# Several re-orderings in a four-stage kernel: shared expert units, delta-rule output scaling on GpSimd, deferred output in the selection stage

### What does this kernel compute?

```python
x = x + mixer(layernorm(x))      # gated scan over chunks, then an MLP
x = x + experts(layernorm(x))    # 8 routed experts (top 2) and one shared
x = x + delta(layernorm(x))      # gated delta rule, below
x = x + select(layernorm(x))     # attention among the best half of the tokens

# experts: the shared part
shared = swiglu((xt @ sw1 + sb1) * (xt @ sw3 + sb3)) @ sw2 + sb2

# delta: q, k, v = silu(causal 4-tap convolution of projections); q, k = l2norm(q), l2norm(k)
state = a * (state - b * (state k) k^T) + b * v k^T        # per token and head
o_t = state q_t
out = out * rsqrt(mean(out * out) + 1e-5) * o_norm_w * silu(x @ Wg)
out = out @ Wo

# select: the 256 tokens of the highest gate
o = softmax(q k^T / sqrt(dh)) v @ Wo
out = zeros.at[idx].set(o * gate[idx])
```

### Which lines change?

In the experts stage five units of the shared expert (2, 2 and 1 between the routing steps) stand in each of the eight batches; the 24 that remain follow the routing, as 24 did before. A batch's down products are issued after the next batch's second unit. The blank stores are cut into shares, one behind each input load.

In the delta stage GpSimd multiplies the outputs by their scales and gates. The inverse roots of the output squares and of the key squares are computed by one chain over 64 columns instead of two over 32. ScalarE makes the first two key copies ahead of the second pair of diagonals, applies the two query activations earlier among the convolution steps, and the projection of the next batch's last key moves ahead of the query Gram products. Convolution 4 of the next batch moves from the end of one step to the start of the next.

In the selection stage a batch's first scores and the next transposes are issued among the preceding batch's output products, and its spreading in two halves in the next step.

Experts, SyncE and TensorE (ScalarE and VectorE follow the same order):

```diff
+        FILL = (2, 2, 1)
+        FILLED = sum(FILL)
-            for n in range(NB):
-                sp.dma_start(xs_d[n * BLK:(n + 1) * BLK, 0:DEST], blank[:, :]).then_inc(zeroed, 16)
+            def clear_blocks(n0, n1):
+                for n in range(n0, n1):
+                    sp.dma_start(xs_d[n * BLK:(n + 1) * BLK, 0:DEST], blank[:, :]).then_inc(zeroed, 16)
+            share = NB // (BATCH - 1)
+            clear_blocks(0, share)
...
                 sp.dma_start(xin[:, b % 2, :, :], tok(x_in, b)).then_inc(x_loaded[b % 2], 16)
+                clear_blocks((b - 1) * share, b * share if b < BATCH - 1 else NB)
...
             for b in range(BATCH):
+                u = b * FILLED
                 hidden(b)
-                if b >= LAG:
-                    up(b - LAG, 0, 3)
-                logits(b)
-                if b >= LAG:
-                    up(b - LAG, 3, 6)
+                if b == 0:
+                    logits(b)
+                    units(u, u + FILL[0] + FILL[1])
+                else:
+                    units(u, u + FILL[0])
+                    logits(b)
+                    units(u + FILL[0], u + FILL[0] + FILL[1])
                 turn(b)
-                if b >= LAG:
-                    up(b - LAG, 6, NU)
+                units(u + FILL[0] + FILL[1], u + FILLED)
                 bias2(b)
-                if b >= LAG:
-                    down(b - LAG)
...
-            for i in range(BATCH - LAG, BATCH):
-                up(i, 0, NU)
-                down(i)
+            units(BATCH * FILLED, SHARED_U)
+            down(BATCH - 1)
```

Delta rule, TensorE:

```diff
                     m.then_inc(s["vtp"], 1)
-                pe.wait_ge(s["act"], b * CONV + CONV)
+                for n in range(EARLY + 4, V0):
+                    next_key(b, n)
+                pe.wait_ge(s["act"], b * SHIFT + SHIFT)
+                pe.wait_ge(s["qact"], b * TURN + TURN)
...
                 m.then_inc(s["nqt"], 1)
-                for n in range(EARLY + 4, V0):
-                    next_key(b, n)
```

Delta rule, ScalarE:

```diff
                     squares(2), squares(3)
+                    k_out(0), k_out(1)
                     diagonals(1)
-                    for c in range(NC):
-                        k_out(c)
+                    k_out(2), k_out(3)
...
-                    for n in range(13, SHIFT):
-                        step(n, SHIFT - 1)
-                    for n in range(SHIFT, CONV):
-                        query_silu(n)
+                    step(13, SHIFT - 1), step(14, SHIFT - 1), step(15, SHIFT - 1)
+                    query_silu(SHIFT)
+                    step(16, SHIFT - 1)
+                    query_silu(SHIFT + 1)
+                    step(17, SHIFT - 1)
```

Delta rule, GpSimd:

```diff
+            def scale_outputs(pb):
+                pool.wait_ge(s["onm"], pb + 1)
+                for t in range(TT):
+                    pool.tensor_tensor(o[:, t, :, :], o[:, t, :, :], orr[:, t, :].unsqueeze(2).broadcast_to([P, H, V]), ALU.mult)\
+                        .then_inc(s["ogm"], 1)
+                for t in range(TT):
+                    pool.wait_ge(s["ogm"], pb * TT + t + 1)
+                    m = pool.tensor_tensor(o[:, t, :, :], o[:, t, :, :], gate[:, t, :].rearrange("p (h v) -> p h v", v=V), ALU.mult)
+                m.then_inc(s["yf"], 1)
...
                 pool.memset(Xc, 0.0).then_inc(s["xz"], 1)
+                if b:
+                    scale_outputs(b - 1)
```

Delta rule, VectorE:

```diff
-                    cD(rsqrt(dve, cD, orr, om, ot))
-                    cD(dve.tensor_tensor(orr, orr, rq, ALU.mult))
-                    for t in range(TT):
-                        cD(dve.tensor_tensor(o[:, t, :, :], o[:, t, :, :], over_v(orr[:, t, :]), ALU.mult), wait=(t == TT - 1))
-                    for t in range(TT):
-                        m = dve.tensor_tensor(o[:, t, :, :], o[:, t, :, :], gate[:, t, :].rearrange("p (h v) -> p h v", v=V), ALU.mult)
-                    m.then_inc(s["yf"], 1)
...
+                def inverse_roots(first_slot, slots):
+                    part = lambda n: th[:, 1, (n + first_slot) * Q:(n + first_slot + slots) * Q]
+                    cE.start(0 if first else pb + 1)
+                    cE(rsqrt(dve, cE, part(8), part(6), part(10)))
+                    cE.end()
...
+                    else:
+                        output_squares()
+                        key_squares()
+                        inverse_roots(0, 2)
+                        output_scales()
```

Selection, TensorE (VectorE's last multiply-add follows its two halves):

```diff
+            def first_scores(a, half):
+                if half == 0:
+                    pe.wait_ge(s["kT"], 2 * a + 2)
+                    if a:
+                        pe.wait_ge(s["on"], a)
+                elif a:
+                    pe.wait_ge(s["oT"], a)
+                    pe.wait_ge(s["o2"], a)
+                score_half(a, 0, half)
...
             for a, b in steps:
-                if a is not None:
-                    scores(a, 0)
-                if b is not None:
+                if a is None:
                     turn_h(b)
-                if a is not None:
+                else:
+                    if a:
+                        spread_back(a - 1, 0)
                     max_rows(a, 0)
...
-                    scores(a, 1), max_rows(a, 1), scores_turned(a, 1), values(a, 0), scores(a, 2)
+                    scores(a, 1)
+                    if a:
+                        spread_back(a - 1, 1)
+                    max_rows(a, 1), scores_turned(a, 1), values(a, 0), scores(a, 2)
...
-                    turn_out(a), project_out(a), spread_back(a)
+                    turn_out(a)
+                if b is not None:
+                    first_scores(b, 0)
+                if a is not None:
+                    project_out(a)
+                if b is not None:
+                    if b + 1 < BATCH:
+                        turn_h(b + 1)
+                    first_scores(b, 1)
+            spread_back(BATCH - 1, 0), spread_back(BATCH - 1, 1)
```

More of the change, by code:

```diff
@@ L697, in bias2, with units @@
                 m.then_inc(b2_ready, 1)
[L699 to L704, removed]
-                    c, part = n // 2, n % 2
-                    u = i * NU + n
+            def units(first, last):
+                for u in range(first, last):
+                    i, n = u // NU, u % NU
+                    c, part = n // 2, n % 2
+                    if u == 0:
+                        pe.wait_ge(ws_loaded, 64)
+                    if n == 0:
+                        pe.wait_ge(xT_ready, i + 1)
+                    if n == 2 and i:
+                        down(i - 1)
                     if u >= 2:
@@ L859, in sig, with units @@
                 act.activation(gs[:, 0:SEQ], gm[:, 0:SEQ], ACT.Sigmoid, scale=ALPHA).then_inc(sg_ready, 1)
[L861 to L865, removed]
+            def units(first, last):
+                for u in range(first, last):
+                    i, n = u // NU, u % NU
+                    if u == 0:
+                        act.wait_ge(ws_loaded, 64)
                     act.wait_ge(up_ready, u + 1)
@@ L874, in _ @@
             for b in range(BATCH):
+                u = b * FILLED
                 hidden(b)
-                if b >= LAG:
-                    up(b - LAG, 0, 3)
+                if b:
+                    units(u, u + FILL[0])
                 exps(b)
-                if b >= LAG:
-                    up(b - LAG, 3, 6)
+                units(u + (FILL[0] if b else 0), u + FILL[0] + FILL[1])
                 turn(b)
[L882 to L885, removed]
+                units(u + FILL[0] + FILL[1], u + FILLED)
+            units(BATCH * FILLED, SHARED_U)
             def turn_block(j, sx):
@@ L1010, in gated, with units @@
                 dve.wait_ge(prod_ready, u + 1)
[L1012 to L1020, removed]
+            def units(first, last):
+                for u in range(first, last):
+                    i, n = u // NU, u % NU
+                    if u == 0:
+                        dve.wait_ge(ws_loaded, 64)
+                    if n == 0:
+                        link2.start(i)
+                    unit(u, n, i * HT + n // 2, ps[:, 2 * (n % 2) + 1, :], b13[SH], hid[:, i % 2, n // 2, :], SEQ)
+                    if n == NU - 1:
+                        link2.end()
+                    if n == 2 and i:
+                        down(i - 1)
             def unit(u, n, q, in0, b3, out, width):
@@ L1042, in _ @@
             for b in range(BATCH):
-                if b >= LAG:
-                    up(b - LAG, 0, 3)
+                u = b * FILLED
+                if b:
+                    units(u, u + FILL[0])
                 shift(b)
-                if b >= LAG:
-                    up(b - LAG, 3, 5)
+                if b:
+                    units(u + FILL[0], u + FILL[0] + 1)
                 route(b)
@@ L1050, in _ @@
                     norm(b + 1)
-                if b >= LAG:
-                    up(b - LAG, 5, NU)
+                units(u + (FILL[0] + 1 if b else 0), u + FILLED)
                 begin(b)
-                if b >= LAG:
```

(96 more changed lines are left out.)

42 lines of the change are left out of this document (26 added, 16 removed).

### What does the profiler show before the change?

One profiled execution on the slowest core, in us unless ns is written; L12 is line 12 of the kernel. 1 busy time (PEld: TensorE's weight loads), 2 busy tenths in 40 slices (PEclk: granted clock), 3 DMA queues, 4 the chain that ended last, 5 costly groups with the idle time before them and its releaser, 6 DMA issues. The chain is left out here.

```text
span 3485.6 us, 47976 instructions
## 1 busy us (share of the span) xinstructions
PE 2991.6 (86%) x17674; PEld 2232.9 (64%) x17674; DVE 2349.6 (67%) x5745; ACT 1279.4 (37%) x2513; POOL 186.8 (5%) x181
## 2 busy tenths in 40 slices
PE   4999954888999999995488999999899989478887
PEld 2656542544599999993257676776767678355554
DVE  6877723455477777777578887888888784354552
ACT  2343311222244444442254535445453542133332
POOL 0000000003411010110000000000000000000000
PEclk8999976999999999997699999999999997699988
DMA  2000045002299999996201111111111100100000
GB/s 68 13 25 19 7 120 67 13 6 100 94 320 315 326 317 323 318 317 216 90 26 38 37 62 47 41 37 38 40 51 46 47 20 1 64 13 25 13 19 13
DMA packets 203644, 326.80 MB, mean 94 GB/s; under 512 B 37449, under 2 KB 157522, under 8 KB 202258
## 3 DMA queue, kind: packets, MB, share of 16 engines
q1 hardware_dynamic: 196930, 305.97, 26.6%
q0 software_dynamic: 6480, 17.77, 1.3%
HBM read 275.18 MB, written 48.50 MB: 93 GB/s over the span
## 5 line engine op out<-in xcount | busy, mean ns | idle before, releaser
L767 PE MATMUL ex_ps<-ex_xbT,ex_w 128*128 128x128 f32 x4544 | 530.3, 275 | 0.5 <-issue 0.5
L767 PEld LDWEIGHTS ex_ps<-ex_xbT,ex_w 128*128 128x128 f32 x4544 | 524.0, 192 | 4.3 <-issue 0.7
L1389 PE MATMUL de_ps<-de_hT,de_w 128*128 128x512 f32 x640 | 311.4, 631 | 24.1 <-DMA de_w<-in_w_kqv_dram 19.1
L896 ACT ACTIVATE ex_t<-ex_ps,ex_b 128x128 f32<-128x128 f32 x568 | 208.8, 368 | 334.2 <-PE ex_ps L767 316.4
L711 PE MATMUL ex_ps<-ex_xT,ex_w 128*128 128x512 f32 x512 | 230.5, 607 | 12.5 <-DVE ex_gl L1008 9.1
L1389 PEld LDWEIGHTS de_ps<-de_hT,de_w 128*128 128x128 f32 x640 | 123.5, 203 | 152.4 <-issue 144.5
L1008 DVE SCALAR_TENSOR_TENSOR ex_gl<-ex_ps,ex_b,ex_t 128x128 f32<-128x128 f32 (+1 forms) x316 | 123.7, 392 | 136.6 <-ACT ex_t L896 67.2
L711 PEld LDWEIGHTS ex_ps<-ex_xT,ex_w 128*128 128x128 f32 x512 | 98.0, 195 | 131.9 <-issue 115.0
L1008 DVE SCALAR_TENSOR_TENSOR ex_gm<-ex_ps,ex_b,ex_t 128x128 f32<-128x128 f32 (+1 forms) x316 | 122.0, 386 | 47.9 <-ACT ex_t L869 46.6
L1864 DVE SCALAR_TENSOR_TENSOR de_ya<-de_kx,de_taps,de_ya 128x512 f32<-128x512 f32 x192 | 142.9, 750 | 15.2 <-ACT de_ya L1657 10.7
L177 PE MATMUL mx_ps<-mx_hT,mx_w_in 128*128 128x512 f32 x320 | 142.3, 600 | 8.3 <-ACT mx_hT L249 8.3
(11 more groups left out here) (386 smaller groups left out, 5740.7 us busy)
## 6 DMA issues: line engine op xcount, KB each, us to landing
ex_w<-in_w_all_dram SPq DMA_DIRECT2D x144, 1024.0 KB, 6.2
ex_w<-in_w_all_dram SPq DMA_DIRECT2D x72, 512.0 KB, 8.6
de_w<-in_w_kqv_dram SPq DMA_DIRECT2D x80, 256.0 KB, 3.1
de_ab<-alpha_d SPq DMA_DIRECT2D x8, 2048.0 KB, 7.1
ex_xb<-ex_xs_d SPq DMA_DIRECT2D x71, 129.0 KB
ex_xs_d<-ex_blank SPq DMA_DIRECT2D x71, 128.5 KB, 8.1
ex_w<-ex_y_d SPq DMA_DIRECT2D x16, 512.0 KB, 6.1
mx_xin<-in_x_dram SPq DMA_DIRECT2D x8, 512.0 KB, 3.9
```

The lines of the kernel that those rows point to most:

```text
L767: m = pe.matmul(ps[:, n % 4, x * BLK:(x + 1) * BLK], w[:, k, part * HID + c * P:part * HID + (c + 1) * P], xbT[sx][:, k, :], start=(k == 0 ...
L896: act.activation(t1[:, n % 2, 0:BLK], ps[:, n % 4, 0:BLK], ACT.Identity, bias=b13[s][:, 0, n:n + 1]).then_inc(t1_ready, 1)
L1389: m = pe.matmul(ps[:, n % 2, :], w[:, g % SLOTS, k, n % 2 * P:(n % 2 + 1) * P], hT[:, k, :], start=(k == 0), stop=(k == KT - 1))
```

### What were the times without the change?

| what | before |
|---|---|
| time, median of 3 (range) | 3486.49 us (3484.98 to 3487.21) |
| profiled execution: time / span | 3487.34 us / 3485.6 us |
| mean granted clock of TensorE | 0.912 |
| TensorE matmul busy | 2991.6 us (86%) |
| VectorE busy | 2349.6 us (67%) |
| ScalarE busy | 1279.4 us (37%) |
| GpSimd busy | 186.8 us (5%) |

### Did it help?

Run time went down by 1.8%.

The changed kernel takes 3422.45 us (median of 4 runs, 3421.59 to 3423.03) against 3485.73 us before: a ratio of 0.9824, 95% interval 0.9805 to 0.9844. About 63 us are gained. The profiled execution's span falls from 3485.6 to 3421.2 us.

The account below looks back on a forecast made before the run. TensorE was taken as the busiest engine in all three changed stages, so the gain was what it stops waiting for: 38 us experts, 45 us delta rule and 30 us selection sum to 113 us, giving 3374 us, range 3325 to 3425 us.

Parts of the forecast that it names:

- Experts: Experts stage: shared-expert units spread over eight batches and delayed blank stores fill part of TensorE's idle 66 us, saving 38 us.
- Selection: Selection stage: first scores, next transposes and delayed spreading fill TensorE's gaps, about 4 us a batch, 30 us in all.
- Delta rule: Delta stage: shorter TensorE waits for key copies, query activation and inverse, less GpSimd's charge: net 6.5 us, seven times, 45 us.
- late outputs: Delta stage: GpSimd's scalings end later than VectorE's did, with other work standing between; charged 1.5 us a batch.
- the strongest way to the other side: Delta stage: slow GpSimd scalings hold back gate copies and output projection 17 us a batch, about 3494 us; no chance given.
- The inverse was to start some 5 us sooner: Delta stage: VectorE loses eight scalings and one root chain, shortening TensorE's wait of about 1.2 us for the inverse.
- the waits of 3.2 us (key copies) and 3.6 us (query activation): Delta stage: TensorE's waits per batch, which the new orders of ScalarE and of the projections were to go at.

### Why was the prediction partly right: two stages gained more than forecast, the delta stage lost?

The predicted time was 3374 us with a range of 3325 to 3425 us; measured were 3422.45 us. "Faster" was right, and the range just holds the time, but the sum was 113 us and the gain 63 us, and one of its three terms had the wrong sign. That the range holds the time is luck: two terms were too small by some 38 us together, and one too large by 85 us.

**Main cause.** The gain comes from the experts stage (about 54 us; the delta stage begins 52.3 us earlier although the stage ahead of them ends 1.8 us later) and the selection stage (52.1 us). The delta stage gives 40.0 us of it back: with the delta stage of before in the changed kernel the time is 3380.81 us. The main part of this loss is the new order of ScalarE's key copies: with that order alone put back, and all else as changed, the time is 3389.91 us. In the new order TensorE reaches VectorE's inverse about 3 us earlier than before, while the second pair of diagonals, which VectorE needs first, is copied later and the inverse ends about 2 us later. So TensorE waits 5.75 us there in one piece instead of 1.19 us, and the clock falls behind that wait. GpSimd's scalings do not make the difference to the kernel before, since with them back on VectorE the time is still 3418.17 us, but they use up what the move was to save: with nearly all work taken from them the time is 3349.26 us.

**Experts: 38 us forecast, about 54 us measured.** TensorE is kept busier, as was forecast, but the row was read wrongly. The stretch from 440 to 560 us was taken for the routing of three batches. It holds the end of the stage before, up to 481 us, a wait of 19 us at the experts' start, which the changed kernel has too, and the routing of only two batches. Much of its idle time was a single wait of 30.5 us for the third batch's input, whose load was issued behind the blank stores (495.1 to 535.2 us); afterwards no wait of this kind is longer than 4.6 us. From 440 to 560 us TensorE is busy for 86.1 us instead of 53.7, with the granted clock at 0.84 instead of 0.65. From 440 to 800 us it is busy for 290.5 us instead of 259.7, which is 31 us more work done by then, and over the first 240 us of them at a higher clock (0.84 and 0.89 against 0.65 and 0.85). The clock's share was not in the term. How the 54 us divide between the blank stores and the units woven in is not shown, as neither was put back alone.

**Selection: 30 us forecast, 52.1 us measured.** Between the first batch's end and the last store TensorE's busy time fell from 338.2 us (of 423 us) to 319.1 us (of 373 us) for about as many matmuls, with the granted clock at 0.98 instead of 0.88, that is, nearly always at 2.4 GHz. So 19 of the 50 us in these stretches are matmuls that run at the higher clock, and the other 31 us are gaps closed, what was forecast. The clock's share was left out of the term. This is read from the two traces; no part of this stage was put back alone.

**Delta rule: 45 us of gain forecast, 40.0 us of loss measured.** Three steps of this term failed.

First, GpSimd's scalings were charged 1.5 us for late outputs, and the strongest way to the other side was held to be late gates. The gates wait for 0.6 us a batch; only in the last batch, which has no next one beside it, does TensorE wait longer for the scaled outputs, 15.5 us instead of 11.6. What GpSimd costs is VectorE's time: each of its eight multiplies reads SBUF for 1.04 us or more, and VectorE's small operations beside it go from 0.19 to about 1 us. The inverse was to start some 5 us sooner; its key scaling did start so, 8.0 us behind the output squares' last operation instead of 13.0 (2168.43 to 2176.43 us after, 2208.16 to 2221.19 us before), although 2.24 of the 8.0 us are the wait for the diagonals; but the next steps took 11.1 instead of 4.2 us. The Trainium skill states such a contention (SBUF — State Buffer, "Who interferes with whom"): VectorE and GpSimd share a pair of SBUF ports; a VectorE instruction with two SBUF inputs contends with a GpSimd instruction that reads SBUF, not with one that only writes, and the later one is blocked for the whole instruction. The traces agree: 1.04 us for VectorE's multiply beside GpSimd's multiplies, 0.19 us beside 11.1 us of GpSimd memsets. With nearly all work taken from the scalings the inverse's last transpose did end 5.0 us sooner than before, 37.1 us behind the output squares' last operation in place of 42.1, and the kernel took 3349.26 us; with memsets in their place it took 3371.72 us. With the scalings put back on VectorE it took 3418.17 us, the same as the changed kernel within the intervals, so the move to GpSimd was worth nothing.

Second, the waits of 3.2 us (key copies) and 3.6 us (query activation) were taken off in full. Both vanished, but the work behind them runs into the next wait. Before, TensorE reached the inverse 41.3 us behind the output squares' last operation and could go on at 42.5 us, a wait of 1.2 us. After, it gets there at 38.5 us and can go on at 44.2 us, a wait of 5.75 us. With the key copies' order put back the two are 41.6 and 42.7 us. So the price of taking off the wait for key copies was overlooked twice: the 3.2 us come back at the inverse, and the diagonals come later, so that VectorE waits 2.24 us for them instead of 0.81 us. Likewise the last key's projection, moved ahead to fill the query wait, left the scan's start without work: 2.1 us of wait there. Putting that projection back gave 3407.97 us.

Third, the clock was not in the sum. Behind the wait of 5.75 us the first 32 matmuls took 7.09 us; behind a wait of 1.12 us, with the key copies' order put back, the same 32 took 3.79 us, about the ratio of the two levels, 1.2 and 2.4 GHz. The 20 us from shortly before the end of each wait show a granted clock of 0.74 and 1.00. Before, matmuls were slower behind the wait for key copies, where in one batch 16 transposes took 3.38 us and the 16 ahead of it 1.91 us; that loss is gone, but the new one is larger. Over the whole delta stage TensorE is busy for 1183.7 us instead of 1156.7 for 7328 matmuls in both, and its waits add up to 153.6 us instead of 140.7. So some 27 of the 40 us are slower matmuls and 13 us are more waiting.

What stays open: how the 42 us divide exactly between the key copies' order (about 33 us alone) and the last key's projection (about 14 us alone), which overlap, and what the merged root chain and the new place of convolution 4 are worth by themselves; none was run in combination or alone on the kernel before. A new wait of 1.8 us a batch for VectorE early in the scan stays in both of these runs, and it is not shown what causes it.

### What carries over to other kernels?

Before taking a wait off a sum, look where the freed engine stops next: a saving counts only up to the slack at that wait, which here was 1.2 us against 3.2 us saved, and several short waits gathered into one long one can cost clock as well. Work moved to GpSimd was not free for VectorE here, as it fell beside a dependent chain of small operations that it stretched; read VectorE's durations beside it, not only its busy share (67% before, 68% after). When several changes are taken in together, measure each stage by marks in the trace: two of them may hide that the third loses.

### What did the runs show of the hardware that was not expected?

A GpSimd multiply of 128x512 float32 took 1.04 us (by the scales) or 1.26 us (by the gates) alone, against VectorE's 0.69 us. The four by the gates took 4.92 us in the last batch, with VectorE idle, and 6.76 us beside VectorE's operations in the batch shown, so both engines are held up. Copies on VectorE are held up as well as multiplies: one of 128x32 took 1.07 instead of 0.17 us and one of 128x1024 took 2.02 instead of 1.05 us beside GpSimd's multiplies, and 0.22 and 1.19 us beside its memsets; the small transpose between them took 0.24 to 0.25 us in every case. In the selection stage, with gaps of up to 2.9 us closed or shortened, the granted clock was 0.98 instead of 0.88, and TensorE's busy time fell by 19 us of the 50 us gained.
